# Two row tiles per VectorE and ScalarE instruction in the first stage of a quantised FFN

### Which function is being tuned?

```python
h = layernorm(x1) * ln_g + ln_b                 # (10000, 1024), x1 = x + graph convolution
# quantised linear: amax = quantile(|h|, 0.995), s = 127 / amax, q = clip(round(h*s), -128, 127) / s
#                   weights ternary: clip(round(w/gamma), -1, 1) * gamma
h = gelu(qlinear(h, w1))                        # w1: 1024 -> 64
out = x1 + qlinear(h, w2)                       # w2: 64 -> 1024
```

### What was edited?

Buffers `qs`, `qt` and `pT` are two pairs deep instead of four tiles deep, with the same bytes. `rounded`, `bounded` and ACT's Relu take both tiles of a pair in one instruction of 128x2048, PE turns over both tiles and signals once, and then multiplies both. The semaphores of rounding, bounding, turning and moving count pairs. The order of the steps, counted in pairs, is kept: `largest` of pair p-2 after `bounded` of pair p, gelu and Abs of pair p-1 after the Relu of pair p.

```diff
@@ -1386,8 +1386,8 @@
     HALF = P // 2
     with ExitStack() as top2:
         with ExitStack() as c:
-            qs = sb(c, "h_q", [P, 4, D], BF16)
-            qt = sb(c, "h_qT", [P, 4, D], BF16)
+            qs = sb(c, "h_q", [P, 2, 2, D], BF16)
+            qt = sb(c, "h_qT", [P, 2, 2, D], BF16)
             ga = sb(c, "h_abs", [P, 2, P])
             top16 = sb(c, "h_top", [P, 2, 16])
             identb = sb(c, "h_ident", [P, P], BF16)
@@ -1395,7 +1395,7 @@
             w1sumf = sb(c, "h_w1sumf", [P, H])
             neg = sb(c, "h_neg", [P, P], BF16)
             pos = sb(c, "h_pos", [P, 1])
-            pT = [ps(c, f"h_pT{i}", [P, D], BF16) for i in range(4)]
+            pT = [ps(c, f"h_pT{i}", [P, 2, D], BF16) for i in range(2)]
             pu = [ps(c, f"h_pu{i}", [P, 512]) for i in range(2)]
             s_id, s_kap, s_r, s_q, s_T, s_qt, s_u, s_G, s_A, s_top, s_c, s_dve = (sem(c, "h_" + n) for n in (
                 "constants_ready", "scales_ready", "rounded", "q_ready", "turned", "qT_ready", "multiplied",
@@ -1403,17 +1403,13 @@
 
             with nc.Block() as block:
 
-                def tiles_over(eng, body, st=None, per=0):
-                    for k in range(8):
+                def tiles_over(eng, body, by=1):
+                    for k in range(0, 8, by):
                         body(Tile(0, k))
                     with eng.Fori(1, 9) as i:
-                        if st:
-                            st.enter(i, 1, per)
-                        for u in range(8):
+                        for u in range(0, 8, by):
                             body(Tile(i, u, 8))
-                    if st:
-                        st.leave(8)
-                    for k in range(72, TILES):
+                    for k in range(72, TILES, by):
                         body(Tile(0, k))
 
                 def place(t):
@@ -1426,7 +1422,7 @@
                         s, _ = place(t)
                         if isinstance(t.i, int) and t.t < 8:
                             return
-                        sp.wait_ge(s_q, t.t - 7)
+                        sp.wait_ge(s_q, t.half - 3)
                         if t.last:
                             sp.dma_start(h2_buf[0:TAIL, s, :], h2_dram[LAST * P:N, :]).then_inc(h2_in[s], 16)
                         else:
@@ -1456,21 +1452,22 @@
                 @block.tensor
                 def _(pe):
                     def turn(t):
-                        pe.wait_ge(s_q, t.t + 1)
-                        after(pe, s_qt, t.t - 3)
-                        for d in range(DC):
-                            last = nc.tensor.matmul(pT[t.slot][:, d * P:(d + 1) * P], qs[:, t.slot, d * P:(d + 1) * P],
-                                                    identb[:, :], start=True, stop=True, is_transpose=True)
+                        pe.wait_ge(s_q, t.half + 1)
+                        after(pe, s_qt, t.half - 1)
+                        for u in range(1 if t.last else 2):
+                            for d in range(DC):
+                                last = nc.tensor.matmul(pT[t.po][:, u, d * P:(d + 1) * P], qs[:, t.po, u, d * P:(d + 1) * P],
+                                                        identb[:, :], start=True, stop=True, is_transpose=True)
                         last.then_inc(s_T, 1)
 
                     def hidden(t):
 
-                        pe.wait_ge(s_qt, t.t + 1)
+                        pe.wait_ge(s_qt, t.half + 1)
                         after(pe, s_G, t.half - 1)
                         rows = slice(t.odd * H, (t.odd + 1) * H)
                         nc.tensor.matmul(pu[t.po][rows, 0:P], w1sum[:, :], neg[:, :], start=True, stop=False)
                         for d in range(DC):
-                            last = nc.tensor.matmul(pu[t.po][rows, 0:P], w1T[:, d, :], qt[:, t.slot, d * P:(d + 1) * P],
+                            last = nc.tensor.matmul(pu[t.po][rows, 0:P], w1T[:, d, :], qt[:, t.po, t.odd, d * P:(d + 1) * P],
                                                     start=False, stop=(d == DC - 1))
                         last.then_inc(s_u, 1)
@@ -1478,12 +1475,13 @@
                         if t.plus(2).within(0, TILES):
                             turn(t.plus(2))
                         hidden(t)
+                        if not t.last:
+                            hidden(t.plus(1))
 
                     pe.wait_ge(s_id, 6)
                     pe.wait_ge(s_kap, 1)
                     turn(Tile(0, 0))
-                    turn(Tile(0, 1))
-                    tiles_over(pe, both)
+                    tiles_over(pe, both, 2)
 
                 @block.scalar
                 def _(act):
@@ -1498,17 +1496,17 @@
                         nc.scalar.activation(ga[0:rows, t.po, 0:n], g, ACT.Abs).then_inc(s_A, 1)
 
                     def step(t):
-                        act.wait_ge(s_T, t.t + 1)
-                        after(act, s_u, t.t - 3)
-
-                        nc.scalar.activation(qt[:, t.slot, :], pT[t.slot][:, :], ACT.Relu, bias=pos[:, 0:1]).then_inc(s_qt, 1)
-                        if t.odd and t.plus(-2).within(0, TILES):
+                        act.wait_ge(s_T, t.half + 1)
+                        after(act, s_u, t.t - 2)
+
+                        n = 1 if t.last else 2
+                        nc.scalar.activation(qt[:, t.po, 0:n, :], pT[t.po][:, 0:n, :], ACT.Relu, bias=pos[:, 0:1]).then_inc(s_qt, 1)
+                        if t.plus(-2).within(0, TILES):
                             gelu(t.plus(-2))
 
                     act.wait_ge(s_id, 6)
                     act.wait_ge(s_kap, 1)
-                    tiles_over(act, step)
-                    gelu(Tile(0, 77))
+                    tiles_over(act, step, 2)
                     gelu(Tile(0, 78))
 
                 @block.vector
@@ -1527,15 +1525,18 @@
 
                     def rounded(t):
                         s, turn = place(t)
-                        dve.wait_ge(h2_in[s], 16 * turn + 16)
-                        v.tensor_scalar(h2_buf[:, s, :], h2_buf[:, s, :], kap[:, 0:1], MAGIC, ALU.mult, ALU.add)\
+                        n = 1 if t.last else 2
+                        for u in range(n):
+                            dve.wait_ge(h2_in[s + u], 16 * turn + 16)
+                        v.tensor_scalar(h2_buf[:, s:s + n, :], h2_buf[:, s:s + n, :], kap[:, 0:1], MAGIC, ALU.mult, ALU.add)\
                             .then_inc(s_r, 1)
 
                     def bounded(t):
 
-                        dve.wait_ge(s_r, t.t + 1)
-                        after(dve, s_T, t.t - 3)
-                        v.tensor_scalar(qs[:, t.slot, :], h2_buf[:, place(t)[0], :], -MAGIC, QMAX, ALU.add, ALU.min).then_inc(s_q, 1)
+                        dve.wait_ge(s_r, t.half + 1)
+                        after(dve, s_T, t.half - 1)
+                        s, n = place(t)[0], 1 if t.last else 2
+                        v.tensor_scalar(qs[:, t.po, 0:n, :], h2_buf[:, s:s + n, :], -MAGIC, QMAX, ALU.add, ALU.min).then_inc(s_q, 1)
 
                     def largest(t):
@@ -1548,15 +1549,15 @@
                             v.max(top16[:, t.po, 8:16], ga[:, t.po, HALF:P]).then_inc(s_top, 1)
 
                     def step(t):
-                        if t.plus(1).within(0, TILES):
-                            rounded(t.plus(1))
+                        if t.plus(2).within(0, TILES):
+                            rounded(t.plus(2))
                         bounded(t)
-                        if t.odd and t.plus(-4).within(0, TILES):
+                        if t.plus(-4).within(0, TILES):
                             largest(t.plus(-4))
 
                     rounded(Tile(0, 0))
-                    tiles_over(dve, step)
-                    for k in (75, 77, 78):
+                    tiles_over(dve, step, 2)
+                    for k in (76, 78):
                         largest(Tile(0, k))
 
         first.close()
```

### What did one profiled run look like?

The page is one execution under the profiler, slowest core; times in us unless marked ns, Lnnn a source line. Parts: engine busy times, 40 slices in busy tenths (PEclk is TensorE's granted clock), DMA queues, the critical chain, the costliest instruction groups (busy, mean ns, idle before and its releaser), DMA issues. The chain is left out here.

```text
span 1438.3 us, 24851 instructions
## 1 busy us (share of the span) xinstructions
PE 1148.5 (80%) x7475; PEld 632.2 (44%) x7475; DVE 1233.3 (86%) x2591; ACT 737.0 (51%) x969; POOL 632.5 (44%) x394
## 2 busy tenths in 40 slices
PE   1699999999999999999999999999801888113232
PEld 1555554555555555555555555555401676100000
DVE  8777799899999999998889889888567999778887
ACT  8355556565656566666566656656310999100000
POOL 1244654656565656565656565655341233000000
PEclk9799999999999999999999999999955999555555
DMA  3224434444444444444444444443230997889999
GB/s 149 104 103 147 156 109 146 161 146 160 146 160 146 160 146 160 146 160 146 157 145 152 139 154 148 155 144 114 97 134 17 325 382 301 332 332 399 413 415 389
DMA packets 77577, 273.14 MB, mean 190 GB/s; under 512 B 11068, under 2 KB 11076, under 8 KB 77540
## 3 DMA queue, kind: packets, MB, share of 16 engines
q1 hardware_dynamic: 59236, 210.74, 41.2%
q10 hardware_dynamic: 11264, 40.97, 7.0%
q0 software_dynamic: 7040, 21.00, 4.7%
HBM read 149.74 MB, written 122.92 MB: 190 GB/s over the span
## 5 line engine op out<-in xcount | busy, mean ns | idle before, releaser
L880 PE MATMUL prod<-Whi,yhi 128*128 128x512 f16 x1264 | 376.7, 380 | 2.8 <-PEq L376 2.8
L880 PE MATMUL prod<-Wlo,yhi 128*128 128x512 f16 x1264 | 376.4, 379 | 0.0
L880 PE MATMUL prod<-Whi,ylo 128*128 128x512 f16 x1264 | 376.4, 379 | 0.0
L802 POOL TENSOR_TENSOR rows_b<-rows_b,lng 128x1024 f32<-128x1024 f32 x79 | 189.0, 2392 | 102.6 <-ACT rows_b L828 101.7
L296 POOL TENSOR_TENSOR rows_b<-rows_a,rows_b 128x1024 f16<-128x1024 f32 x40 | 85.2, 2131 | 260.5 <-ACT rows_b L284 252.9
L804 POOL TENSOR_TENSOR rows_b<-rows_b,lnb 128x1024 f32<-128x1024 f32 x79 | 188.7, 2388 | 6.2
L880 PEld LDWEIGHTS prod<-Wlo,yhi 128*128 128x128 f16 x1264 | 123.8, 98 | 149.7 <-issue 1.0
L880 PEld LDWEIGHTS prod<-Whi,ylo 128*128 128x128 f16 x1264 | 123.8, 98 | 149.5 <-issue 0.6
L880 PEld LDWEIGHTS prod<-Whi,yhi 128*128 128x128 f16 x1264 | 120.6, 98 | 133.6 <-issue 3.6
L314 PE MATMUL zT<-ident,rows_a 128*128 128x128 f32 x632 | 149.6, 281 | 5.8 <-ACT rows_a L274 3.0
L922 DVE SCALAR_TENSOR_TENSOR mask<-rows_b,brk 128x1024 f32<-128x1024 f32 (+1 forms) x75 | 150.8, 2010 | 1.9 <-ACT rows_b L837 1.9
(11 more groups left out here) (273 smaller groups left out, 1899.2 us busy)
## 6 DMA issues: line engine op xcount, KB each, us to landing
rows_a<-in_x SPq DMA_DIRECT2D x78, 512.0 KB, 4.5
x_rows<-x SPq DMA_DIRECT2D x78, 512.0 KB, 2.9
h_rows<-rows_b SPq DMA_DIRECT2D x78, 512.0 KB, 4.8
h_in<-h_rows SPq DMA_DIRECT2D x78, 512.0 KB, 5.2
x_resident<-x_rows SPq DMA_DIRECT2D x40, 512.0 KB, 15.2
out_rows<-x_resident ACTq DMA_DIRECT2D x40, 512.0 KB, 5.7
o_x<-x_rows SPq DMA_DIRECT2D x38, 512.0 KB, 6.7
out_rows<-o_x ACTq DMA_DIRECT2D x38, 512.0 KB, 6.6
```

Source lines behind the costliest of these rows:

```text
L802: nc.gpsimd.tensor_tensor(hs[:, b.slot, :], hs[:, b.slot, :], lng[:, :], ALU.mult).then_inc(S["h1_ready"], 1)
L880: last = nc.tensor.matmul(prod[t.odd][:, hh], y[:, t.odd, dd], W[:, d, hh], start=(d == 0 and y is yhi and W is Whi), stop=(d == DC - 1 an ...
```

### How fast was the old version?

| | before |
|---|---|
| median of 3 runs | 1438.88 us (1437.59 to 1439.98) |
| the profiled execution's own time | 1439.98 us, span 1438.3 us |
| DVE / PE / ACT busy in the whole span | 1233.3 us (86%) / 1148.5 us (80%) / 737.0 us (51%) |
| 1160 to 1200 us, inside the stage: DVE / ACT / PE busy | 40.00 / 38.13 / 35.31 us of 40 |
| the same stretch: DMA share, GB/s, granted clock | 0.99 to 1.00, 375 to 381, 1.00 |
| x1 loads just behind the stage, 1240 to 1280 us | 409 to 410 GB/s |

### What was expected?

The prediction took a chain from bounding p-1 through turning, Relu, gelu, Abs and 8-largest to bounding p+1 as the bound: 6.8 us for two pairs, 0.6 us more on 38 pairs; 1438.9 + 23 = 1462 us, range 1452 to 1473 us.

### Faster or slower?

Change in run time: +1.5%.

| | before | after |
|---|---|---|
| median (4 runs each) | 1438.82 us (1437.59 to 1439.98) | 1460.86 us (1459.13 to 1462.57) |
| ratio | | 1.0153, 95% interval 1.0136 to 1.0171 |
| the profiled execution's own time and span | 1439.98, 1438.3 us | 1459.13, 1457.0 us |
| the stage, first rounding to last 8-largest | 1109.5 to 1226.9: 117.4 us | 1108.1 to 1247.0: 138.9 us |
| behind the stage | 211.4 us | 210.0 us |

By the medians the kernel became 22.0 us slower. The two profiled executions, whose own times are 19.2 us apart, show where: the stage takes 21.5 us more, while what lies ahead of it and what lies behind it are each 1.4 us shorter. The distance of two 8-largest, from the first to the last full one (1119.99 to 1226.02 us before, 1120.04 to 1246.09 after), grew by 0.53 us; 38 of those are 20 us.

A forecast was written before the change was run, and what follows sets the result against it.

The forecast's parts named there:

- The forecast that a pair would take 3.4 us: In the stage's steady stretch, the chain across engines sets a pair's time: 0.6 us more on each of 38 pairs, 23 us.
- a sum of six terms: Chain for two pairs: turnings 1.2, double Relu 2.0, gelu and Abs 0.66, signals 0.3, 8-largest 0.26, rounding and bounding 2.4 us.
- The 2.4: DVE's roundings and boundings of a pair, predicted to fall from 2.53 to about 2.4 us when merged.
- The forecast that merging saves only fixed parts: On ACT and DVE: double Relu about 2.0 us, 0.2 less than two singles; alone, a pair at about 2.6 us.
- The forecast that the chain's only slack before was about 0.2 us: Before the change, ACT's Abs ends at 1168.31, just 0.2 us before DVE wants it at 1168.51.
- The way to the other side: Abs results still in time: merging saves 0.2 us on each of 38 pairs, loads as floor, 1431 us; faster had chance 0.10.
- That nothing behind the stage gives time back: Stages behind start when this one ends and give nothing back, so all 23 us reach the total.

### Why the prediction came true

The main cause: the merging made a chain between the engines longer than the work of any engine. DVE takes the 8-largest of pair p-2 right after bounding pair p, and that result stands on ACT behind the Relu of pair p-1, which needs PE's turning and DVE's bounding of pair p-1. With whole pairs the way round takes 6.62 us for two pairs, and the mean distance of two 8-largest over the stage is 3.32 us, where DVE has 2.59 us of work. DVE then stood idle 30.3 us before the 8-largest, against 4.7 before, the stage grew from 117.4 to 138.9 us, and the kernel from 1438.8 to 1460.9 us (ratio 1.0153, 1.0136 to 1.0171).

**The forecast that a pair would take 3.4 us.** It was a sum of six terms, 6.8 us for two pairs. Measured in one turn of the chain: the pair's turnings 1.07 us (forecast 1.2), double Relu 1.97 (2.0), gelu and Abs from the Relu's end 0.64 (0.66), 8-largest 0.27 (0.26), rounding and bounding of a pair 2.41 (2.4), signals 0.26 (0.3: bounding to turning, turning to Relu, Abs to 8-largest). That is 6.62 us; the turnings were set too high, by 0.13 us (the ends of PE's instructions are modelled in the profile, so what is shown is turnings and signals together, 1.33 against 1.5). The 2.4 fits for another reason than the one given: it was worked out as the time that DVE gives to the two instructions, which measured 2.33 us from start to next start, while the chain runs on to the end of the bounding, 2.41.

The total came closer than its parts, and that is in part luck. The 38 pairs cost 20 us where 23 was forecast. The first 8-largest starting 1.5 us later was not in the sum, nor was a fall of TensorE's granted clock (0.54 and 0.50 in two short stretches), which lengthened two turns of the chain by 0.7 and 0.8 us. The medians then differ by 22.0 us, the two profiled executions by 19.2. The kernel came to 1460.9 us where 1462 was forecast.

**The forecast that merging saves only fixed parts.** It held: DVE's round of a pair fell from 2.79 to 2.59 us, a double Relu took 1.97 us where two single ones took 2.21, and on DVE, from start to next start, two single roundings took 1.32 us and the merged one 1.19, two single boundings 1.20 and the merged one 1.14. DVE's saving was put at 0.13 us and came to 0.20. The Trainium skill ("Perfetto Trace Analysis", Optimizing Scalar/DVE Operations) puts the fixed part of a DVE instruction on SBUF at about 60 ns of busy time and says that grouping can improve throughput if the engine is saturated. For the fixed part the trace agrees in the bounding (0.06 us saved by one instruction less) and not in the rounding, which saved 0.13. For the grouping the measurement goes the other way: DVE was busy 40.00 us of 40 before, its own round did become shorter, and the pair still took 0.53 us longer, because the grouped instructions lengthened a chain that DVE itself is on. The Trainium skill's ScalarE budget ("ScalarE: Activation LUTs", Rules for kernel authors), about 0.3 us and 0.83 ns an element, would be 2.0 us for the double Relu by an estimate; 1.97 was measured.

**The forecast that the chain's only slack before was about 0.2 us.** It was about right in the steady stretch, but not in all of it: with the tiles kept single and the 8-largest one pair later the kernel took 1435.35 us, 0.9965 (0.9951 to 0.9979) of before. The old kernel already lost a few microseconds there, mostly at its start: 2.13 us of DVE's wait before the very first 8-largest, behind ACT's first gelu with its table load of 1.28 us, and distances of 3.18 and 3.36 us soon after.

**That it is this chain and not the coarse hand-over as such** is shown by two runs that keep every pair and buffer. With the next pair's rounding put behind the bounding, which takes 1.19 us out of the chain, the kernel took 1439.58 us (0.9997 of before), and its chain measured 5.44 us for two pairs instead of 6.62. With the 8-largest one pair later it took 1442.05 us (1.0012), by the ratios some 20 us less than the changed kernel; as the same edit gave the single tiles 5 us, about 15 of these belong to the pairs. That each half adds to the chain is shown by two more: with pairs on DVE alone the kernel took 1458.87 us and with pairs on ACT alone 1454.71, against 1439.63 before on that chip.

**The way to the other side**, 1431 us with the 8-largest in time and the loads as the floor, did not come about, and the runs show how far it was open. With the 8-largest one pair later pairs do run at 2.59 us where their load is there, but in the profiled execution, the slowest of ten, loads came late 18 times and cost DVE 15.0 us. With half the bytes per load the stage took 109.0 us instead of 125.0, at 2.58 us a pair. With whole loads they came at 338 to 369 GB/s from 1140 to 1220 us, and not at the 410 GB/s of the loads behind the stage from which the forecast took its floor.

**That nothing behind the stage gives time back** held to 1.4 us: from the last 8-largest to the end it was 211.4 us before and 210.0 after.

### What carries over to other kernels?

Before merging instructions on two engines that feed each other, write down the loop through them: which instruction waits for which, how many steps back, and the sum of durations and signals divided by those steps. If that comes near the busiest engine's own round, a merge that saves 0.2 us of fixed parts can cost 0.5 us a round by doubling the grain of the hand-over. The order of the instructions can then be changed: moving an instruction that the chain does not need out of it, or taking a result one step later, gave back 22 and 20 us here. After that the next limit has to be looked for. In this kernel neither brought the pairs below the time of the kernel before (1439.58 and 1442.05 us, against 1439.24 and 1439.63); the fastest of all was the one with single tiles and the 8-largest one pair later, 1435.35 us, so here the merging was not worth having.

### What did the runs show of the hardware?

The granted clock of TensorE fell inside the stage, which had not been expected from a stretch that ran at 1.00 before. PE had idled 1.98 us up to 1179.32, having been busy 1.34 of the 3.3 us of the first window below; in the next 2.7 us the granted clock was 0.54, close to its lower level of 1.2 GHz, and a pair's turning took 1.67 us from its start to the first product instead of 0.99. Windows of the changed kernel, columns as above:

```profile
1176.00:1179.30 3.30, 1.34 (x26) 1.07 (x23) 2.81 (x5) 2.80 (x4) 1.27 (x1) 1.00 1.00 372
1179.30:1182.00 2.70, 2.68 (x30) 2.48 (x31) 2.61 (x4) 0.81 (x1) 1.03 (x1) 0.54 0.60 199
```

The two distances of 8-largest around it sum to 7.34 us, against 6.62 in the turn walked through above: an idle engine that is on the chain can lengthen the chain further, here by about 0.7 us. It happened once more: after 2.18 us of idle up to 1193.48 the granted clock was 0.50, the lower level, from 1194 to 1196, and the two distances sum to 7.45 us. After idle times of 2.13 and 2.28 us up to 1200.93 and 1207.79 it stayed at 1.00, so the length of one idle time does not tell it.

The loads were the other surprise. With pairs and the late 8-largest they came at only 338 to 355 GB/s from 1160 to 1200 us, with a DMA share of 0.95 to 0.97, though DVE was waiting for them. In the kernel before, where slots are given back one by one, it was 375 to 381 GB/s; but there DVE set the pace, as two tiles (1,048,576 bytes) in 2.78 us are 377 GB/s. That slots come free two at a time does not explain the low rate alone: with the rounding behind the bounding they do so too, and the loads came at 377 to 378 GB/s with no wait of DVE for one. There a load has a rounding more until it is wanted; whether that makes the difference was not tested.
